# Two graph layers on eight cores: features loaded once and transposed on TensorE, bias rows spread by TensorE, self loops put on the diagonal, both first products ahead of the aggregates

## The chip, the cores and the metric

One Trainium2 chip, 8 cores, one launch. Each core works on two of the sixteen graphs and talks to no other core. The metric is the device time in microseconds (us) of the slowest core. All data are float32; products are made of float32r halves ("hi" and "lo").

## What is computed

Per graph: N = 512 nodes, F = 256 features, adjacency `A` (512x512).

```
Ah = A + I ;  dh = rsqrt(rowsum(Ah)) ;  An = dh * Ah * dh
x  = layernorm(x + relu(An @ x @ kernel + bias))
Xw = x @ Wv + bv ;  sj, si = Xw @ aw ;  S = A * exp(leaky_relu(sj + si + ab))
T  = S / (rowsum(S) + 1e-12)
H  = x @ Wk[0] + (T @ x) @ Wk[1] + (T @ T @ x) @ Wk[2] + bk[0] + bk[1] + bk[2]
x  = layernorm(x + relu(H))
```

## The kernel before

The order of every engine is written out by hand; the engines meet only through semaphores. A graph's 512 rows are four tiles of 128 (NB = 4), its 256 features two blocks of 128 (FB = 2). Each float32 operand is split: ScalarE (ACT) copies it to a float32r `hi`, VectorE (DVE) subtracts to get `lo`, and TensorE (PE) makes three products, hi*hi, lo*hi and hi*lo, per term (`three_passes`, L227 to L234). PSUM has eight banks, handed out by tables (L46 to L55).

The first layer of graph g goes through these steps. The transposed features `xt` come from HBM as an input of their own (L188); they and the kernel weights are split; `xk` = x @ kernel is made on PE (for graph 0 in six sweeps `xk0_*`, L236 to L254, which begin with the first feature block; for graph 1 by `xk1`, L256). The adjacency tiles `at` are split by `high_adj` (L436) and `low_adj` (L610). `degrees` (L262) sums them on PE with a matrix of ones, `pick_degrees` (L615) takes the diagonal of that on DVE (its sum starts at 1.0, for the self loop), and `root_degrees` (L908, GpSimd, called POOL) raises it to -1/2. `high_xkd`, `low_xkd` (L440, L623) scale and split `xk`; `aggregate(g, i)` (L286) is 12 matmuls of 256 columns, for row tile i. The self loop is added apart: ACT's `self_loop` (L447) scales `xk` by dh squared, POOL's `add_loop_bias` (L918) adds the bias, which DMA has spread over 128 partitions (L207), and DVE's `make_h0` (L630) takes the aggregate times dh plus that. Then come `make_r0` (relu and the sum with x, L636), `row_stats`, `moments`, `add_eps`, POOL's `root`, and `norm_x1` (L661); PE transposes the result (`turn_x1`, L303), ACT and DVE split it (`high_x1t`, `low_x1t`, L656), and the second layer's products follow (`x1_w2`, `x1_w10`, `s_v2`, `s_v1`), bound together in the same way. `low_w10` (L947) and `low_w2s` (L952) split weights on POOL; `add_bk` (L957) sums three bias rows there.

What sets the order around the change: SP issues all loads on one queue (L197 to L213). PE's order is warm-up matmuls, `xk0`, `degrees(0, *)`, `score_weights`, three of four `xk1`, `degrees(1, 0)`, `aggregate(0, 0)` and `(0, 1)`, the rest of `degrees(1, *)`, `aggregate(0, 2)`, the last `xk1`, `aggregate(0, 3)`, `aggregate(1, 0)`, `turn_x1(0, 0)` and so on (L383 to L432). ACT's order has `high_adj(1, 0)` and `(1, 1)`, which wait for loads of graph 1, ahead of `high_xkd(0, *)`. DVE's order from `make_h0(0, 0)` on (L768 to L801) is one unbroken list for both graphs.

Of the kernel before, what the change touches and what calls it, by code (L numbers as in the profile page):

```python
# [27 lines left out]
P = 128  # L28
# [4 lines left out]
GRAPHS = 2  # L33
# [4 lines left out]
def graph_layers(nc, x, x_t, adj_t, kern, bias, w2, w1, w0, wv_t, small, bk, out):  # L38
# [7 lines left out]
    XK_BANKS = ((0, 1, 6, 7), (2, 2, 3, 3))  # L46
# [10 lines left out]
    with ExitStack() as ctx:  # L57
# [15 lines left out]
        bias0, bias1 = sb("bias0", [P, F]), sb("bias1", [P, F])  # L73
# [4 lines left out]
        ones = sb("ones", [P, 1])  # L78
# [11 lines left out]
        xt = per_graph(sb, "xt", [P, FB, N])  # L90
# [10 lines left out]
        loop = r1  # L101
        deg1, dh, dh2 = (per_graph(sb, n, [P, NB]) for n in ("deg1", "dh", "dh2"))
# [16 lines left out]
        bk_rep = sb("bk_rep", [P, 3, F])  # L119


        ld_kern = [sem(f"ld_kern{f}") for f in range(FB)]
        ld_wv, ld_w2, ld_w10 = sem("ld_wv"), sem("ld_w2"), sem("ld_w10")
        ld_vectors, ld_bias0, ld_bk = sem("ld_vectors"), sem("ld_bias0"), sem("ld_bk")
        ld_xt = [[sem(f"ld_xt{g}_{f}") for f in range(FB)] for g in range(GRAPHS)]
        ld_at = [[sem(f"ld_at{g}_{j}") for j in range(NB)] for g in range(GRAPHS)]
# [10 lines left out]
        bias1_done = sem("bias1_done")  # L137
# [5 lines left out]
        dh2_done, loop_done, loop_bias_done = (per_graph(sem, n) for n in ("dh2_done", "loop_done", "loop_bias_done"))  # L143
# [29 lines left out]
        def xk_ps(g, i):  # L173
            return bank[XK_BANKS[g][i]][:, half(i)] if g else bank[XK_BANKS[g][i]][:, 0:F]

# [10 lines left out]
        def _(sp):  # L186
            def load_xt(g, f):
                sp.dma_start(xt[g][:, f, :], x_t[g, :, f, :]).then_inc(ld_xt[g][f], 16)  # L188

            def load_at(g):  # L190
                for j in range(NB):
                    sp.dma_start(at[g][:, j, :], adj_t[g, :, j, :]).then_inc(ld_at[g][j], 16)  # L192

# [18 lines left out]
            load_x(1)  # L212
            sp.dma_start(bk_rep[:, :, :], bk.partition_broadcast(P)).then_inc(ld_bk, 16)  # L213
# [12 lines left out]
        def _(pe):  # L226
# [21 lines left out]
            def xk0_hi_lo(f):
                pe.wait_ge(kern_lo_done, f + 1)
                for i in range(NB):  # L250
                    last = pe.matmul(xk_ps(0, i), xt_hi[0][:, f, rows(i)], kern_lo[:, f, :], start=False,
                                     stop=(f == FB - 1))
                    if f == FB - 1:
                        last.then_inc(xk_done[0], 1)  # L254

            def xk1(i):  # L256

                pe.wait_ge(xt_lo_done[1], FB)
                three_passes(xk_ps(1, i), [(xt_hi[1][:, f, rows(i)], xt_lo[1][:, f, rows(i)], kern_hi[:, f, :],
                                            kern_lo[:, f, :]) for f in range(FB)]).then_inc(xk_done[1], 1)  # L260
# [127 lines left out]
            for j in range(NB):  # L388
# [46 lines left out]
        def _(act):  # L435
            def high_adj(g, j):  # L436
                act.wait_ge(ld_at[g][j], 16)
                act.activation(ah_hi[g][:, j, :], at[g][:, j, :], ACT.Copy).then_inc(ah_hi_done[g], 1)  # L438

            def high_xkd(g, i):  # L440

                act.wait_ge(xk_done[g], i + 1 if g == 0 else 2 * (i // 2) + 2)
# [3 lines left out]

            def self_loop(g, i):  # L447
                act.wait_ge(dh2_done[g], 1)

                act.wait_ge(xkd_lo_done[g], i + 1 if g == 0 else 2 * (i // 2) + 2)  # L450
                act.activation(loop[g][:, i, :], xk_ps(g, i), ACT.Copy, scale=dh2[g][:, i:i + 1])\
                   .then_inc(loop_done[g], 1)
# [55 lines left out]
            def load_exp():  # L508

                act.wait_ge(const_done, 2)  # L510
                act.activation(table[:, :], ones[:, :], ACT.Exp)

            def high_kern(f):
                act.wait_ge(ld_kern[f], 16)
                act.activation(kern_hi[:, f, :], kern_raw[:, f, :], ACT.Copy).then_inc(kern_hi_done, 1)
# [30 lines left out]
            for i in range(NB):  # L546
                self_loop(1, i)
# [47 lines left out]
        def _(dve):  # L595
            def high_xt(g, f):
                dve.wait_ge(ld_xt[g][f], 16)
                dve.tensor_copy(xt_hi[g][:, f, :], xt[g][:, f, :]).then_inc(xt_hi_done[g], 1)

            def low_xt(g, f):  # L600
                dve.wait_ge(xt_hi_done[g], f + 1)
                dve.tensor_tensor(xt_lo[g][:, f, :], xt[g][:, f, :], xt_hi[g][:, f, :].bitcast(F32), ALU.subtract)\
                   .then_inc(xt_lo_done[g], 1)

            def low_kern(f):
                dve.wait_ge(kern_hi_done, f + 1)
                dve.tensor_tensor(kern_lo[:, f, :], kern_raw[:, f, :], kern_hi[:, f, :].bitcast(F32), ALU.subtract)\
# [7 lines left out]
            def pick_degrees(g):  # L615
# [14 lines left out]
            def make_h0(g, i):  # L630
                dve.wait_ge(agg_done[g], i + 1)
                dve.wait_ge(loop_bias_done[g], i + 1)
                dve.scalar_tensor_tensor(r0[g][:, i, :], bank[AGG_BANKS[g][i]][:, 0:F], dh[g][:, i:i + 1],  # L633
                                         loop[g][:, i, :], ALU.mult, ALU.add).then_inc(h0_done[g], 1)
# [143 lines left out]
            add_eps(0, 0, 0, 2)  # L778
# [284 lines left out]
```

## Time and profile before

| | us |
|---|---|
| runs, median of 3 | 92.01 |
| lowest, highest | 91.43, 92.31 |
| the profiled execution, its own time | 91.97 |
| its span, slowest core (core 7) | 90.2 |
| spans of its cores | 85.0 to 90.2 |

Page of the profile, busy share of the span: PE 83%, DVE 76%, ACT 50%, POOL 37%. The DMA engines are busy nearly all the time from 2.3 us to about 29 us, and carry 6.03 MB of reads. The span runs from the first to the last instruction; the device time has 1.8 us more. Busy time of matmuls overlaps, so distances between starts say more than durations.

### The profile page before, as it was taken

Reading aid. Unit: us, or ns where it says so; the run is one execution under the profiler, and the core shown is the slowest. Engines: PE = TensorE matmul, PEld = TensorE weight load, DVE = VectorE, ACT = ScalarE, POOL = GpSimd, SP = SyncE. Lnnn points to the kernel's source line nnn. Section 1 sums busy time; section 2 is a strip of 40 time slices with the busy share of each in tenths; the row PEclk is TensorE's granted clock in tenths of the full one; section 3 lists DMA queues with packets and bytes.
Section 4 is the critical chain, followed back from the end, with each engine's and each line's share of the span. In section 5 each row is a group of like instructions: output and inputs, shape, how many; then the busy total and the mean of one; then the engine's idle time right before and its main releaser. Section 6 shows DMA issues by size and latency. Waiting matters only on the chain.

```text
span 90.2 us, 1540 instructions; the slowest of 8 cores (85.0 to 90.2 us)
## 1 busy us (share of the span) xinstructions
PE 75.0 (83%) x492; PEld 68.3 (76%) x492; DVE 68.7 (76%) x199; ACT 45.2 (50%) x91; POOL 33.8 (37%) x54
## 2 busy tenths in 40 slices
PE   3974934999999869719999999999999999999500
PEld 3753612999989749609988879889999999999500
DVE  2074838088349999999699965996999788999950
ACT  6032561299303882002239899999965152037150
POOL 3000002400094971994009433004170058766550
PEclk9999997557999999997599999999999999999998
DMA  0969988996972000000000000000000000000533
GB/s 1 225 148 336 197 218 133 305 200 176 330 292 116 11 0 0 0 0 0 0 0 11 0 0 0 0 0 0 7 4 0 0 4 0 7 0 0 233 116 116
DMA packets 4424, 7.18 MB, mean 80 GB/s; under 512 B 576, under 2 KB 2240, under 8 KB 4416
## 3 DMA queue, kind: packets, MB, share of 16 engines
q1 hardware_dynamic: 4416, 7.08, 28.1%
q8 instruction: 4, 0.07, 0.3%
q14 instruction: 4, 0.03, 0.1%
HBM read 6.03 MB, written 1.05 MB: 79 GB/s over the span
## 4 chain that ended last, share of the span: by engine, by line
PE 49%; DMA 15%; DVE 13%; SPq 10%; issue 5%; POOL 3%; POOLq 1%; ACT 1%; DVEq 0%; ACTq 0%
PE bank L230 16%; PE bank L232 16%; PE bank L231 15%; DMA bias<-in_bias 15%; SPq L192 6%; DVE x L663 5%; SPq L188 2%; DVE r_lo L626 1%; PE bank L311 1%; POOL r L921 1%; DVE r L639 1%; PE bank L349 1%; DVE r L633 1%; SPq L199 1%; SPq L204 1%
## 5 line engine op out<-in xcount | busy, mean ns | idle before, releaser
L230 PE MATMUL bank<-r_hi,m_hi 128*128 128x256 f32 x64 | 18.4, 287 | 0.4 <-DVE r_lo L626 0.4
L232 PE MATMUL bank<-r_hi,m_lo 128*128 128x256 f32 x64 | 18.2, 285 | 0.0
L231 PE MATMUL bank<-r_lo,m_hi 128*128 128x256 f32 x64 | 18.2, 284 | 0.0
L230 PEld LDWEIGHTS bank<-r_hi,m_hi 128*128 128x128 f32 x64 | 12.2, 191 | 0.7 <-issue 0.6
L232 PEld LDWEIGHTS bank<-r_hi,m_lo 128*128 128x128 f32 x64 | 12.3, 192 | 0.0
L231 PEld LDWEIGHTS bank<-r_lo,m_hi 128*128 128x128 f32 x64 | 12.2, 191 | 0.1
L939 POOL TENSOR_TENSOR u<-u,bias 128x256 f32<-128x256 f32 x8 | 7.1, 891 | 12.0 <-ACT u L464 11.9
L927 POOL TENSOR_TENSOR rstd<-var_eps,minus_half 128x1 f32<-128x1 f32 (+1 forms) x12 | 7.2, 599 | 11.8 <-DVE var_eps L653 11.6
L438 ACT ACTIVATE m_hi<-at 128x512 fp32r<-128x512 f32 x8 | 5.1, 632 | 8.4 <-DMA at<-in_adj_t 8.1
L612 DVE TENSOR_TENSOR m_lo<-at,m_hi 128x512 fp32r<-128x512 f32 x8 | 5.5, 690 | 4.8 <-ACT m_hi L438 4.6
L230 PE MATMUL bank<-v_hi,m_hi 128*128 128x258 f32 x32 | 9.1, 283 | 0.0
L232 PE MATMUL bank<-v_hi,m_lo 128*128 128x258 f32 x32 | 9.0, 281 | 0.0
L231 PE MATMUL bank<-v_lo,m_hi 128*128 128x256 f32 x32 | 8.9, 280 | 0.0
L505 ACT ACTIVATE xin<-r,shift,rstd 128x256 f32<-128x256 f32 x7 | 4.0, 596 | 8.6 <-POOL shift L933 8.6
L911 POOL TENSOR_TENSOR dh<-deg,minus_half 128x2 f32<-128x2 f32 x4 | 2.7, 700 | 14.8 <-DVE deg L620 14.8
L921 POOL TENSOR_TENSOR r<-r,bias 128x512 f32<-128x512 f32 x4 | 5.1, 1297 | 7.7 <-DMA bias<-in_bias 7.7
L663 DVE TENSOR_SCALAR x<-r,mean_var,rstd 128x256 f32<-128x256 f32 x8 | 7.4, 974 | 0.0
L683 DVE TENSOR_TENSOR at<-at,e_exp 128x512 f32<-128x512 f32 x8 | 5.9, 736 | 1.3 <-ACT e_exp L486 1.2
L230 PE MATMUL bank<-w_hi,t_hi 128*128 128x512 f32 x16 | 6.5, 409 | 0.0
L645 DVE BATCH_NORM_STATS2 stats<-r 128x6 f32<-128x256 f32 x16 | 6.5, 419 | 0.0
L232 PE MATMUL bank<-w_hi,t_lo 128*128 128x512 f32 x16 | 6.3, 393 | 0.0
L231 PE MATMUL bank<-w_lo,t_hi 128*128 128x512 f32 x16 | 6.2, 391 | 0.0
(97 smaller groups left out, 209.4 us busy)
## 6 DMA issues: line engine op xcount, KB each, us to landing
at<-in_adj_t SPq DMA_DIRECT2D x8, 256.0 KB, 9.3
xt<-in_x_t SPq DMA_DIRECT2D x4, 256.0 KB, 7.0
xin<-in_x SPq DMA_DIRECT2D x2, 512.0 KB, 11.8
e_leaky<-in_w SPq DMA_DIRECT2D x2, 256.0 KB, 10.5
out<-xin SPq DMA_DIRECT2D x1, 512.0 KB, 2.9
out<-xin SPq DMA_DIRECT2D x4, 128.0 KB, 1.9
bk_rep<-in_bk SPq DMA_DIRECT2D x1, 384.0 KB, 8.9
kern_raw<-in_kern SPq DMA_DIRECT2D x2, 128.0 KB, 3.7
```

Of the source, the lines that this page charges most:

```text
L192: sp.dma_start(at[g][:, j, :], adj_t[g, :, j, :]).then_inc(ld_at[g][j], 16)
L230: pe.matmul(dst[:, 0:r_hi.shape[-1]], l_hi, r_hi, start=(start and n == 0), stop=False)
L231: pe.matmul(dst[:, 0:r_lo.shape[-1]], l_hi, r_lo, start=False, stop=False)
L232: last = pe.matmul(dst[:, 0:r_hi.shape[-1]], l_lo, r_hi, start=False, stop=(stop and n == len(terms) - 1))
L438: act.activation(ah_hi[g][:, j, :], at[g][:, j, :], ACT.Copy).then_inc(ah_hi_done[g], 1)
L612: dve.tensor_tensor(ah_lo[g][:, j, :], at[g][:, j, :], ah_hi[g][:, j, :].bitcast(F32), ALU.subtract)\
L645: dve.bn_stats(stats[layer][g][:, i, :], src[:, i, :]).then_inc(stat_done[layer][g], 1)
L663: dve.tensor_scalar(x1[g][:, i, :], r0[g][:, i, :], mean_var[0][g][:, i, 0:1], rstd[0][g][:, i:i + 1], ALU.subtract, ALU.mult).then_inc(x1 ...
L683: dve.tensor_tensor(at[g][:, j, :], at[g][:, j, :], e_exp[:, j, :], ALU.mult).then_inc(s_done[g], 1)
L921: pool.tensor_tensor(loop[g][:, i:i + 2, :], loop[g][:, i:i + 2, :], bias0[:, :].unsqueeze(1).to_broadcast([P, 2, F]), ALU.add)\
L927: pool.tensor_tensor(rstd[layer][g][:, i:i + n], var_eps[layer][g][:, i:i + n], minus_half[:, 0:n], ALU.pow).then_inc(rstd_done[layer][g], n)
L939: pool.tensor_tensor(u10[g][:, i, 1, :], u10[g][:, i, 1, :], bias1[:, :], ALU.add)\
```

## The change

The kernel no longer loads the transposed features. `x` is loaded once per graph and transposed on PE into banks 6 and 7 (`turn_x`), and its split reads PSUM. Adjacency loads are merged (3 for graph 0, 2 for graph 1). The weights `kern` (one load), the bias rows (one row each) and the small vectors are issued by ACT. `make_biases` spreads the rows over the partitions with four float32 matmuls of one row; ACT copies the result out. The self loop is added to the diagonal block of each adjacency tile by POOL before the tile is split, and the diagonal block is put back later; `self_loop`, `square_roots`, `add_loop_bias` and `add_bk` go. All of `xk` for graph 0 now stands ahead of `degrees(0, 0)`, all of graph 1's ahead of `aggregate(0, 0)`; six more warm-up matmuls stand between `degrees(0, 1)` and `degrees(0, 2)`.

```diff
-    XK_BANKS = ((0, 1, 6, 7), (2, 2, 3, 3))
+    XK_BANKS = ((0, 0, 1, 1), (2, 2, 3, 3))
+    XT_BANKS = (6, 7)
+    BIAS_BANK = 4
...
+        at_loads = ((slice(0, 2), slice(2, 3), slice(3, 4)), (slice(0, 2), slice(2, 4)))
@@ SP
-            load_xt(0, 0)
-            for f in range(FB):
-                sp.dma_start(kern_raw[:, f, :], kern[:, f, :]).then_inc(ld_kern[f], 16)
-            load_xt(0, 1)
+            load_x(0)
             load_at(0)
-            load_xt(1, 0)
-            load_xt(1, 1)
-            sp.dma_start(vectors[:, :], small).then_inc(ld_vectors, 16)
+            load_x(1)
             sp.dma_start(wv_t_raw, wv_t).then_inc(ld_wv, 16)
             load_at(1)
-            sp.dma_start(bias0[:, :], bias.partition_broadcast(P)).then_inc(ld_bias0, 16)
-            load_x(0)
...
-            load_x(1)
-            sp.dma_start(bk_rep[:, :, :], bk.partition_broadcast(P)).then_inc(ld_bk, 16)
@@ PE
+            def make_biases():
+                pe.wait_ge(const_done, 5)
+                pe.wait_ge(ld_bias0, 16)
+                pe.wait_ge(ld_bk, 16)
+                ps = bank[BIAS_BANK]
+                pe.matmul(ps[:, 0:F], ones[0:1, :], bias_row[:, :], start=True, stop=True)
+                for k in range(3):
+                    last = pe.matmul(ps[:, F:2 * F], ones[0:1, :], bk_row[:, k, :], start=(k == 0), stop=(k == 2))
+                last.then_inc(biases_done, 1)
+            def turn_x(g):
+                pe.wait_ge(const_done, 5)
+                pe.wait_ge(ld_x[g], 16)
+                for f in range(FB):
+                    if g == 1:
+                        pe.wait_ge(xt_lo_done[0], f + 1)
+                    for i in range(NB):
+                        last = pe.transpose(bank[XT_BANKS[f]][:, rows(i)], xin[g][:, i, rows(f)], ident[:, :])
+                    last.then_inc(xt_done[g], 1)
+            def xk(g, i):
+                pe.wait_ge(xt_lo_done[g], FB)
+                pe.wait_ge(kern_lo_done, 1)
+                three_passes(...)
...
-            warm_up_clock()
-            for f in range(FB):
-                xk0_hi_hi(f)
-                xk0_lo_hi(f)
-                xk0_hi_lo(f)
-            for j in range(NB):
-                degrees(0, j)
+            warm_up_clock(WARM_UPS)
+            make_biases()
+            turn_x(0)
+            for i in range(NB):
+                xk(0, i)
+            degrees(0, 0)
+            degrees(0, 1)
+            warm_up_clock(6)
+            degrees(0, 2)
+            degrees(0, 3)
+            turn_x(1)
             score_weights()
-            for i in range(3):
-                xk1(i)
-            degrees(1, 0)
+            for i in range(NB):
+                xk(1, i)
             aggregate(0, 0)
             aggregate(0, 1)
-            for j in range(1, NB):
+            for j in range(NB):
                 degrees(1, j)
             aggregate(0, 2)
-            xk1(3)
             aggregate(0, 3)
@@ ACT (high_adj waits for loop_added; new order)
+            act.dma_start(kern_raw[:, :, :], kern).then_inc(ld_kern, 16)
+            act.dma_start(bias_row[:, :], bias.unsqueeze(0)).then_inc(ld_bias0, 16)
+            act.dma_start(bk_row[:, :, :], bk.unsqueeze(0)).then_inc(ld_bk, 16)
+            act.dma_start(vectors[:, :], small).then_inc(ld_vectors, 16)
             load_exp()
+            take_biases()
+            high_kern()
+            high_xt(0, 0)
+            high_xt(0, 1)
             for j in range(NB):
                 high_adj(0, j)
             high_xt(1, 0)
             high_xt(1, 1)
-            high_adj(1, 0)
-            high_adj(1, 1)
-            for i in range(NB):
-                high_xkd(0, i)
-            self_loop(0, 0)
...
+            high_xkd(0, 0)
+            high_xkd(0, 1)
+            high_xkd(0, 2)
+            high_xkd(0, 3)
+            for j in range(NB):
+                high_adj(1, j)
             high_w2s()
             for i in range(NB):
                 high_xkd(1, i)
-            for i in range(NB):
-                self_loop(1, i)
@@ DVE
             for j in range(NB):
                 low_adj(0, j)
+            pick_degrees(0)
             low_xt(1, 0)
             low_xt(1, 1)
-            pick_degrees(0)
-            low_adj(1, 0)
             take_score_weights()
             sum_score_bias()
             for i in range(NB):
                 low_xkd(0, i)
-            for j in range(1, NB):
+            for j in range(NB):
                 low_adj(1, j)
             make_h0(0, 0)
+            make_r0(0, 0)
+            row_stats(0, 0, 0)
             make_h0(0, 1)
-            make_r0(0, 0)
             make_r0(0, 1)
-            pick_degrees(1)
-            row_stats(0, 0, 0)
             row_stats(0, 0, 1)
             moments(0, 0, 0)
             moments(0, 0, 1)
+            add_eps(0, 0, 0, 2)
+            pick_degrees(1)
             make_h0(0, 2)
-            add_eps(0, 0, 0, 2)
@@ POOL
+            def add_loop(g, j):
+                pool.wait_ge(ld_at[g][load_of_at[g][j]], 16)
+                pool.tensor_copy(diag[g][:, j, :], at[g][:, j, rows(j)]).then_inc(diag_kept[g], 1)
+                pool.wait_ge(const_done, 5)
+                pool.wait_ge(diag_kept[g], j + 1)
+                pool.tensor_tensor(at[g][:, j, rows(j)], at[g][:, j, rows(j)], ident[:, :], ALU.add)\
+                    .then_inc(loop_added[g], 1)
+            def take_loop_back(g, j):
+                pool.wait_ge(ah_lo_done[g], j + 1)
+                pool.tensor_copy(at[g][:, j, rows(j)], diag[g][:, j, :]).then_inc(diag_back[g], 1)
...
             set_constants()
+            for j in range(NB):
+                add_loop(0, j)
             root_degrees(0, 0)
             root_degrees(0, 2)
-            square_roots(0)
-            add_loop_bias(0, 0)
-            add_loop_bias(0, 2)
+            for j in range(NB):
+                add_loop(1, j)
+            for j in range(NB):
+                take_loop_back(0, j)
+            root(0, 0, 0, 2)
             root_degrees(1, 0)
             root_degrees(1, 2)
-            square_roots(1)
-            root(0, 0, 0, 2)
             low_w2s()
-            add_loop_bias(1, 0)
             root(0, 0, 2, 2)
-            add_loop_bias(1, 2)
+            for j in range(NB):
+                take_loop_back(1, j)
             low_w10()
-            add_bk(1)
-            add_bk(2)
```

## Rows read from the trace of the kernel before

**Rows 1.** Spans and granted clock of the cores

```profile
core 0: 85.0 us, clock 0.984
...
core 7: 90.2 us, clock 0.940
```

**Rows 2.** Waits, core 7: engine line waited for: us, times, longest

```profile
POOL r L921 <- DMA bias<-in_bias: 7.7, 1, 7.7
...
PE bank L311 <- DVE x L663: 3.3, 3, 1.9
```

**Rows 3.** Windows, core 7: length, busy per engine (instructions), granted clock, DMA share, GB/s

```profile
10.00:15.00 5.00, 2.73 (x12) 1.29 (x10) 3.45 (x8) 2.31 (x4) 0.00 (x0) 0.96 0.86 194
15.00:22.00 7.00, 6.55 (x32) 6.51 (x33) 3.88 (x16) 4.14 (x10) 1.58 (x3) 0.54 0.87 216
...
35.00:40.40 5.40, 3.02 (x24) 2.62 (x23) 5.29 (x9) 0.00 (x0) 4.58 (x4) 1.00 0.00 0
40.40:53.00 12.60, 12.58 (x70) 11.19 (x71) 11.68 (x35) 7.33 (x15) 4.35 (x6) 0.86 0.01 2
```

**Rows 4.** Timeline of DVE, core 7: start, us, instruction [idle before <- releaser]

```profile
7.94 0.43 DVE L598 CAST t_hi<-xt 128x512 fp32r<-128x512 f32 x1 [1.55 <-DMA xt<-in_x_t]
...
13.33 1.33 DVE L602 TENSOR_TENSOR t_lo<-xt,t_hi 128x512 fp32r<-128x512 f32 x2
...
25.97 0.88 DVE L633 SCALAR_TENSOR_TENSOR r<-bank,dh,r 128x256 f32<-128x256 f32 x2 [2.67 <-POOL r L921]
...
31.57 1.89 DVE L663 TENSOR_SCALAR x<-r,mean_var,rstd 128x256 f32<-128x256 f32 x2
...
36.58 3.69 DVE L663 TENSOR_SCALAR x<-r,mean_var,rstd 128x256 f32<-128x256 f32 x2
...
40.59 1.43 DVE L639 SCALAR_TENSOR_TENSOR r<-r,xin 128x256 f32<-128x256 f32 x2
...
42.27 0.67 DVE L658 TENSOR_TENSOR t_lo<-bank,t_hi 128x512 fp32r<-128x512 f32 x1
```

**Rows 5.** Timeline of POOL, core 7

```profile
0.72 0.20 POOL L967 MEMSET ident<- 128x128 f32 x1 [0.29 <-POOLq L1030]
...
28.33 1.35 POOL L911 TENSOR_TENSOR dh<-deg,minus_half 128x2 f32<-128x2 f32 x2 [1.21 <-DVE deg L620]
...
31.98 1.32 POOL L921 TENSOR_TENSOR r<-r,bias 128x512 f32<-128x512 f32 x1
...
37.73 2.39 POOL L949 TENSOR_TENSOR w_lo<-e_leaky,w_hi 128x1024 fp32r<-128x1024 f32 x1
...
40.93 0.80 POOL L963 TENSOR_TENSOR bias<-bias,bk_rep 128x256 f32<-128x256 f32 x1
```

**Rows 6.** Timeline of ACT, core 7

```profile
17.56 1.37 ACT L438 ACTIVATE m_hi<-at 128x512 fp32r<-128x512 f32 x2 [3.62 <-DMA at<-in_adj_t]
...
29.12 1.57 ACT L444 ACTIVATE r_hi<-bank,dh 128x256 fp32r<-128x256 f32 x4 [1.29 <-POOL dh L911]
```

**Rows 7.** Timeline of PE, core 7

```profile
15.45 1.86 PE L282 MATMUL bank<-vectors,e_exp 128*128 128x2 f32 x8 [1.19 <-DMA e_exp<-in_wv_t]
...
19.45 0.41 PE L230 MATMUL bank<-kern_hi,t_hi 128*128 128x256 f32 x1
19.66 0.41 PE L231 MATMUL bank<-kern_lo,t_hi 128*128 128x256 f32 x1
...
25.08 0.39 PE L268 MATMUL bank<-m_hi,ones_r 128*128 128x512 f32 x1
25.31 0.39 PE L269 MATMUL bank<-m_lo,ones_r 128*128 128x512 f32 x1
...
27.89 0.28 PE L230 MATMUL bank<-kern_hi,t_hi 128*128 128x256 f32 x1
28.02 0.29 PE L231 MATMUL bank<-kern_lo,t_hi 128*128 128x256 f32 x1
...
50.34 1.03 PE L311 MATMUL bank<-ident,x 128*128 128x128 f32 x8
```

More of the change, by code:

```diff
@@ L100, in graph_layers @@
         r1 = per_graph(sb, "r1", [P, NB, F])
-        loop = r1
-        deg1, dh, dh2 = (per_graph(sb, n, [P, NB]) for n in ("deg1", "dh", "dh2"))
+        diag = per_graph(sb, "diag", [P, NB, P])
+        deg1, dh = per_graph(sb, "deg1", [P, NB]), per_graph(sb, "dh", [P, NB])
         score = per_graph(sb, "score", [P, NB, 2])
@@ L118, in graph_layers @@
         w10_raw = e_leaky[:, 0:2, :]
-        bk_rep = sb("bk_rep", [P, 3, F])
-        ld_kern = [sem(f"ld_kern{f}") for f in range(FB)]
+        ld_kern = sem("ld_kern")
         ld_wv, ld_w2, ld_w10 = sem("ld_wv"), sem("ld_w2"), sem("ld_w10")
         ld_vectors, ld_bias0, ld_bk = sem("ld_vectors"), sem("ld_bias0"), sem("ld_bk")
-        ld_xt = [[sem(f"ld_xt{g}_{f}") for f in range(FB)] for g in range(GRAPHS)]
-        ld_at = [[sem(f"ld_at{g}_{j}") for j in range(NB)] for g in range(GRAPHS)]
+        at_loads = ((slice(0, 2), slice(2, 3), slice(3, 4)), (slice(0, 2), slice(2, 4)))
+        load_of_at = ((0, 0, 1, 2), (0, 0, 1, 1))
+        ld_at = [[sem(f"ld_at{g}_{n}") for n in range(len(at_loads[g]))] for g in range(GRAPHS)]
         ld_x = per_graph(sem, "ld_x")
@@ L173, in xk_ps @@
         def xk_ps(g, i):
-            return bank[XK_BANKS[g][i]][:, half(i)] if g else bank[XK_BANKS[g][i]][:, 0:F]
+            return bank[XK_BANKS[g][i]][:, half(i)]
         def turned(g, h):
@@ L248, in xk0_hi_lo @@
[L248 to L260, printed above, removed]
+            def make_biases():
[7 more added lines that the diff above has]
+                last.then_inc(biases_done, 1)
@@ new lines, in turn_x @@
+            def turn_x(g):
[10 more added lines that the diff above has]
+                pe.wait_ge(kern_lo_done, 1)
+                three_passes(xk_ps(g, i), [(xt_hi[g][:, f, rows(i)], xt_lo[g][:, f, rows(i)], kern_hi[:, f, :],
+                                            kern_lo[:, f, :]) for f in range(FB)]).then_inc(xk_done[g], 1)
@@ L262, in degrees @@
             def degrees(g, j):
-                if g == 1 and j == 0:
-                    pe.wait_ge(score_w_taken, 2)
+                if j == 0:
+                    pe.wait_ge(*((score_w_taken, 2) if g == 1 else (biases_taken, 1)))
                 pe.wait_ge(const_done, 5)
@@ L445, in high_xkd @@
                    .then_inc(xkd_hi_done[g], 1)
[L447 to L452, printed above, removed]
             def high_x1t(g, h):
@@ L498, in high_xt, with take_biases @@
             def high_xt(g, f):
-                act.wait_ge(ld_xt[g][f], 16)
-                act.activation(xt_hi[g][:, f, :], xt[g][:, f, :], ACT.Copy).then_inc(xt_hi_done[g], 1)
+                act.wait_ge(xt_done[g], f + 1)
+                act.activation(xt_hi[g][:, f, :], bank[XT_BANKS[f]][:, :], ACT.Copy).then_inc(xt_hi_done[g], 1)
+            def take_biases():
+                act.wait_ge(biases_done, 1)
+                act.activation(biases[:, :, :].rearrange("p k f -> p (k f)"), bank[BIAS_BANK][:, :], ACT.Copy)\
+                   .then_inc(biases_taken, 1)
             def norm_out(g, i):
@@ L510, in load_exp, with high_kern @@
                 act.wait_ge(const_done, 2)
[L511 to L515, printed above, removed]
+                act.activation(table[:, :], ones[:, 0:1], ACT.Exp)
+            def high_kern():
+                act.wait_ge(ld_kern, 16)
+                act.activation(kern_hi[:, :, :], kern_raw[:, :, :], ACT.Copy).then_inc(kern_hi_done, 1)
             def high_w10():
@@ L545, in _ @@
                 high_xkd(1, i)
-            for i in range(NB):
-                self_loop(1, i)
             high_w10()
@@ L631, in make_h0 @@
                 dve.wait_ge(agg_done[g], i + 1)
[L632 removed]
+                dve.wait_ge(biases_taken, 1)
                 dve.scalar_tensor_tensor(r0[g][:, i, :], bank[AGG_BANKS[g][i]][:, 0:F], dh[g][:, i:i + 1],
[L634 removed]
+                                         biases[:, 0, :], ALU.mult, ALU.add).then_inc(h0_done[g], 1)
             def make_r0(g, i):
@@ L749, in _ @@
             set_constants()
-            high_xt(0, 0)
+            low_kern()
             low_xt(0, 0)
-            low_kern(0)
-            low_kern(1)
-            high_xt(0, 1)
             low_xt(0, 1)
```

88 lines of the change are left out of this document (25 added, 63 removed).

## The prediction, made before the changed kernel ran

> **What bounds the kernel now.** I read the cores first. Their spans run from 85.0 us at a granted clock of 0.984 to 90.2 at 0.940 [rows 1], so something that differs from core to core is worth 5 us. The waits and the windows of the slowest core then cut its span in three. (1) The head, to the first `make_h0` on DVE at 25.97: DMA is 0.86 busy, POOL sits 7.7 us for the spread bias [rows 2], and that wait is what holds `make_h0` [rows 4]; PE is granted 0.54 of its clock from 15 to 22 us [rows 3], after it had been busy for only 2.73 of the 5 us before. (2) The middle, 25.97 to the end of `low_x1t(0, 1)` at 42.94 (42.27 + 0.67) [rows 4], 17.0 us in which DVE has hardly a gap while PE idles (3.02 of 5.4 us busy between 35 and 40.4 [rows 3]) and waits 3.3 us for `norm_x1` [rows 2]. (3) The rest, 42.94 to 90.2 = 47.3 us, where PE is the bound (12.58 of 12.6 us busy [rows 3]); the change touches nothing there but one POOL stage. So: span = start of `make_h0(0, 0)` + middle + 47.3. Check: 26.0 + 17.0 + 47.3 = 90.3.
>
> **The head, removed.** The transposed features (1.0 MB) and the spread bias rows go. But in SP's queue the bytes that stand ahead of graph 1's last adjacency tile stay what they were: before, 1.0 MB of `xt`, 0.25 of `kern`, 0.25 of `wv_t`, 2.1 of adjacency; after, the same with `x` in the place of `xt`. The saving lies behind them and pays only through the bias wait (at most the 2.67 us that DVE stood before 25.97 [rows 4]). ACT no longer has graph 1's adjacency (3.62 us of waiting at 17.56 [rows 6]) ahead of `high_xkd(0, *)`.
>
> **The head, step by step.** Before, the first three quarters of a megabyte had landed at 7.94 [rows 4]; after, `kern` goes in parallel on ACT's queue, packets are larger, so I take `x` at about 7.0 (5.5 to 8). Behind `kern` come the bias rows, about 5.8. PE does nothing of use until then.
> - `make_biases`: four float32 matmuls of 256 columns, a kind that no row shows. From below 0.12 us each, as float32r of 256 columns (27.89 to 28.02 [rows 7]), 0.5 in all; a transpose of 128 float32 columns takes about 0.12 (eight in 1.03 [rows 7]), so 256 columns 0.24; from above twice the half-clock pitch of float32r, 0.42, so 1.7 in all. I take 1.7, as the transpose row shows float32 columns already at twice the price of float32r before the full product is made.
> - Eight transposes 0.9; the first block is done at 7.5 + 0.45. ACT: `take_biases` 0.6 (it starts at 7.6), `high_kern`, two `high_xt`, each 512 columns wide at 0.6 to 0.7 (two in 1.37 [rows 6]): done at about 10.1. DVE behind: `low_xt` 0.67 each (1.33 for two [rows 4]). `xk(0, 0)` may start at about 10.8.
> - `xk(0)`: 24 matmuls at 0.12 = 2.9 us, or at 0.21 (19.45 to 19.66 [rows 7]) = 5.1 at half clock. Between the end of the warm-up at 4.9 and 10.8, PE has 2.6 us of work. In rows 3 a stretch with PE half idle was followed by one at half clock, so I count most of `xk(0)` at half: 4.6. It ends at 15.4.
> - The self loop on POOL, a copy and an addition of 128x128 per tile: no such row. The 128x128 memset took 0.20, the 128x256 addition 0.80 [rows 5]; so between 0.4 and 1.6 us a tile, and I take 0.8. For graph 0 all of it is over by 14 and hides behind `xk(0)`. If `xk(0)` ran at full clock, it would still be hidden.
> - `degrees(0, *)` eight matmuls at 0.23 (25.08 to 25.31 [rows 7]) = 1.8, and six warm-ups between them, 1.4: the degrees are done at 18.7. The warm-ups buy clock and cost 1.4 us on the path.
> - From there (D): `pick_degrees` and POOL's two powers (1.35 [rows 5]) end at D + 2.1. PE: `turn_x(1)` 0.9, `score_weights` 1.4 to 2.6 (eight in 1.7 at half clock [rows 7]), `xk(1)` 2.9, `aggregate(0, 0)` 1.4: D + 6.8. ACT: `high_xt(1)` 1.2, then `high_xkd(0)` 1.57 [rows 6] to D + 3.2. DVE: `low_xt(1)`, the score vectors, `low_xkd(0)` 1.6 to D + 4.6, then four `low_adj(1)` at 0.6 to D + 7.1; these read two SBUF operands while POOL adds and removes diagonals, +0.4. POOL reaches `add_loop(1, *)` only after its powers, D + 2.1 to D + 5.3, and `high_adj(1, 3)` ends at D + 5.9: just hidden.
> So `make_h0(0, 0)` starts at D + 7.5 = 26.2. Before 25.97: the head gains nothing on this core. What was a wait for DMA is now a chain of TensorE, ACT and DVE work that starts late; PE's work before `aggregate(0, 0)` grew by `turn_x`, `make_biases`, the last `xk1` and six warm-ups.
>
> **The middle.** In the old trace DVE stands still whenever POOL holds a large operation. Two `norm_x1` take 1.89 and 3.69 [rows 4], each ending as POOL's 1.32 and 2.39 operations end (33.30 and 40.12 [rows 5]), where two alone take some 0.85; two `make_r0` take 1.43 [rows 4] in place of 0.8 across POOL's 0.80 [rows 5]. That is 1.0 + 2.8 + 0.6 = 4.4 us of stalls. After, `add_loop_bias` and `add_bk` are gone. `take_loop_back(1, *)` (four short copies) stands where `norm_x1(0, 2)` and `(0, 3)` fall due, so these stall some 0.4. But `low_w10` (2.39 [rows 5]) comes right behind, onto `make_r0(1, 0)` and `(1, 1)`, and I let it stall them 2.2. New waits: `root_degrees(1)` stands behind `root(0, 0, 0, 2)` and `pick_degrees(1)` behind `add_eps`, so DVE idles about 0.8 at `low_xkd(1)`. Sum: 17.0 - 4.4 + 2.6 + 0.8 = 16.0, and 0.3 for four `degrees(1)` in the place of three: 16.3. The bounds are 14.1 (`low_w10` falls beside operations that don't stall) and 17.2.
>
> The Trainium skill ("SBUF — State Buffer", "SBUF: two separate sides") says that the pair of ports shared by VectorE and GpSimd is an exclusive lock, and that a VectorE operation with two SBUF inputs contends as well as a fast one-input mode. By that rule `low_w10` stalls `make_r0`, as the 1.43 us row agrees; were only the one-input operations stopped, the middle would be 14.1 and the sum below 2.2 lower. For `make_biases` "FP8 and Floating Point Precision" counts four passes for true float32; by it, as an estimate, four times 0.12 for each of the four, 1.9 in all.
>
> **Sum.** 26.2 + 16.3 + 47.3 = 89.8 us of span. The profiled execution has 91.97 for 90.2, 1.8 outside the span; so 91.6, beside a median of 92.01. About 1% is what a measurement of this kernel can tell from no change: 91.1 to 92.9 counts as no change.
>
> **Rivals.**
> - B, the head is shorter than I say. If PE keeps its full clock (`xk(0)` 2.9, not 4.6) and the bias matmuls take 0.5, D is 15.8, `make_h0` starts at 23.3 and the time is 88.7; with the clock alone 89.9, and where `low_w10` also finds immune operations, 86.5. For it: core 0 had 0.984 of clock and 85.0 us [rows 1] with the same code, and the new order of ACT no longer hangs on late loads. Against it: PE's idle 5.9 us after the warm-up, of which it can fill 2.6, is more than what went ahead of the half clock in rows 3.
> - C, a second stretch at half clock, which ends on the other side. `turn_x(1)` and `score_weights` stand together at D, and the 2-column matmuls of the latter were themselves made at half clock in rows 7. If the clock falls there or has not recovered by then, the six warm-ups, half the degrees, `score_weights`, `xk(1)` and `aggregate(0, 0)` take 0.21 in the place of 0.12: up to 1.2 + 1.1 + 2.2 + 1.1 = 5.6, of which I count half, +2.8: 94.4. It decides as soon as PE's path (D + 6.8) passes DVE's (D + 7.5), that is after 0.7 us. For it: only the slowest of eight cores counts, and each has its own clock. Against it: PE has work without a break from 10.8 on.
> - That the loads saved don't matter, as argued, is part of my forecast.
>
> **Chances.** My forecast 0.42, B 0.30, C 0.28. My forecast alone spans 90.6 to 92.6. The range, with parts of B and C: 88.4 to 94.6. Faster by over 1%: B and a quarter of my own case, 0.40. Within 1%: 0.28. Slower by over 1%: 0.32.
>
> **What would show each step.** Right: `xk(0, 0)` starts near 10.8 with a granted clock of half about it; `make_h0(0, 0)` starts at 26 on the slow cores and with no DMA as releaser, with spans of the cores closer together than 5.2 us; both late `norm_x1` together under 1.5 us, and a long `make_r0` that ends with `low_w10`; middle near 16.3. Wrong: `make_h0(0, 0)` before 24 on the slowest core (B), or a second window near 0.5 of clock between 18 and 28 us (C); a copy on POOL over 1 us, which would put the self loops on the path; or a last part that isn't 47 us, which would mean that PE's bound there isn't what I took it for.

## The result, and where the prediction missed

| | median, us | lowest to highest | before, same chip | ratio, 95% |
|---|---|---|---|---|
| the changed kernel | 97.34 | 96.34 to 97.83 | 92.16 | 1.054 [1.047, 1.062] |
| the same again, with its profile | 97.18 | 96.53 to 97.81 | 92.06 | 1.058 [1.048, 1.067] |

Slower by over 5%, where 91.6 us was predicted, with 94.6 as the upper end. Medians and ranges, here and below, are of all executions, while a ratio compares only fast ones, since some executions of every kernel ran a few per cent longer at a lower granted clock. One execution of the first row (273.53 us, TensorE working some three times slower on every core) is left out of its range and ratio, though not of its median (96.84 without it), and since it was the profiled one, all rows here are from the second.

**Where the time went.** The prediction cut the span in head, middle and rest; so do I, on the slowest core, now core 5:

| core 5, us | predicted | measured | difference |
|---|---|---|---|
| head, to `make_h0(0, 0)` | 26.2 | 32.83 | +6.6 |
| middle, to the end of `low_x1t(0, 1)` | 16.3 | 16.0 | -0.3 |
| rest | 47.3 | 46.2 | -1.1 |
| span | 89.8 | 95.1 | +5.3 |

The whole miss is in the head, and more than all of it. Spans and clocks of the cores, to be held against [rows 1]:

```profile
core 4: 90.9 us, clock 0.925
core 5: 95.1 us, clock 0.920
```

The fastest core is now as slow as the slowest was. The waits of core 5:

```profile
ACT biases L488 <- PE bank L235: 9.2, 1, 9.2
...
POOL diag L899 <- DMA at<-in_adj_t: 7.5, 1, 7.5
```

Its windows (columns as in [rows 3]):

```profile
5.00:10.00 5.00, 0.65 (x2) 0.50 (x2) 0.00 (x0) 0.00 (x0) 0.57 (x2) 0.82 0.87 208
10.00:15.00 5.00, 5.00 (x16) 3.57 (x14) 0.62 (x2) 1.65 (x3) 2.22 (x7) 0.50 1.04 303
15.00:20.00 5.00, 3.59 (x17) 3.49 (x17) 3.77 (x7) 2.67 (x5) 0.00 (x0) 0.50 0.54 193
20.00:25.00 5.00, 5.00 (x24) 4.42 (x23) 0.00 (x0) 0.00 (x0) 0.00 (x0) 0.81 0.00 0
25.00:32.83 7.83, 7.49 (x65) 7.32 (x64) 7.23 (x21) 5.58 (x11) 6.28 (x13) 1.00 0.01 2
```

From 5 to 10 us TensorE is busy for 0.65 us and every other compute engine hardly more. Half clock follows for over 12 us (9.45 to 21.79 by the pitches below), where [rows 3] had it from 15 to 22. It covers the bias matmuls, the transposes and all of `xk(0)`. After that the clock is full.

TensorE's timeline shows what it waited for, and at what pitch it then ran (start, us, instruction, count [idle before, releaser]):

```profile
9.45 1.19 PE L233 MATMUL bank<-bias_row,ones 1*128 1x256 f32 x2 [4.35 <-DMA bk_row<-in_bk]
10.43 2.76 PE L235 MATMUL bank<-bk_row,ones 1*128 1x256 f32 x6
13.12 1.97 PE L246 MATMUL bank<-ident,xin 128*128 128x128 f32 x8
16.51 0.58 PE L221 MATMUL bank<-kern_hi,t_hi 128*128 128x256 f32 x1 [1.41 <-DVE t_lo L587]
...
21.79 0.44 PE L262 MATMUL bank<-m_hi,ones_r 128*128 128x512 f32 x1
...
22.77 1.55 PE L370 MATMUL bank<-warm_up 128*128 128x512 f32 x6
...
25.09 1.04 PE L246 MATMUL bank<-ident,xin 128*128 128x128 f32 x8
```

Read the starts. The bias rows, 4 KB in all, land at 9.45, and TensorE has stood for them for 4.35 us. A float32 matmul of one row is two instructions here, so the four are eight; with them TensorE needs 3.67 us (9.45 to 13.12). The chain through ACT and DVE to `xk(0, 0)` takes 3.4, `xk(0)` 5.3, degrees with warm-ups 3.3, and from there to `make_h0` 7.7. On DVE's timeline (to be held against [rows 4]):

```profile
16.37 2.49 DVE L597 TENSOR_TENSOR m_lo<-at,m_hi 128x512 fp32r<-128x512 f32 x4
...
29.70 3.21 DVE L597 TENSOR_TENSOR m_lo<-at,m_hi 128x512 fp32r<-128x512 f32 x4
32.83 0.47 DVE L618 SCALAR_TENSOR_TENSOR r<-bank,dh,biases 128x256 f32<-128x256 f32 x1
...
40.08 0.72 DVE L648 TENSOR_SCALAR x<-r,mean_var,rstd 128x256 f32<-128x256 f32 x2
...
43.92 0.73 DVE L648 TENSOR_SCALAR x<-r,mean_var,rstd 128x256 f32<-128x256 f32 x2
...
44.96 2.97 DVE L624 SCALAR_TENSOR_TENSOR r<-r,xin 128x256 f32<-128x256 f32 x2
...
48.19 0.67 DVE L643 TENSOR_TENSOR t_lo<-bank,t_hi 128x512 fp32r<-128x512 f32 x1
```

and on POOL's (against [rows 5]):

```profile
9.27 0.29 POOL L899 COPY diag<-at 128x128 f32<-128x128 f32 x1 [7.49 <-DMA at<-in_adj_t]
9.72 0.45 POOL L902 TENSOR_TENSOR at<-at,ident 128x128 f32<-128x128 f32 x1 [0.15 <-POOL diag L899]
...
45.01 2.64 POOL L934 TENSOR_TENSOR w_lo<-e_leaky,w_hi 128x1024 fp32r<-128x1024 f32 x1
```

Here the middle went nearly as forecast. The two pairs of `norm_x1` fell from 1.89 and 3.69 [rows 4] to 0.72 and 0.73. In their place `make_r0(1, *)` (L624) takes 2.97 us, ending 0.3 after `low_w10`. A self loop costs POOL 0.29 + 0.45 of busy time a tile, hidden for graph 0.

### The profile page after: what moved, and what is told of

It reads as the page before. It is cut to its first block, busy times and chain, and to the rows that moved or that the text cites. A ratio compares the mean times of both kernels' runs of the same rounds, so it can differ in the third digit from the quotient of the medians.

```text
span 271.7 us, 1612 instructions; the slowest of 8 cores (258.9 to 271.7 us)
## 1 busy us (share of the span) xinstructions
PE 263.5 (97%) x522; PEld 221.0 (81%) x522; DVE 63.7 (23%) x196; ACT 44.0 (16%) x85; POOL 32.4 (12%) x70
## 4 chain that ended last, share of the span: by engine, by line
PE 97%; DVE 1%; POOL 0%; ACT 0%; issue 0%; POOLq 0%
PE bank L221 25%; PE bank L222 25%; PE bank L223 24%; PE bank L370 6%; PE bank L246 3%; PE bank L235 3%; PE bank L262 2%; PE bank L263 2%; PE bank L300 2%; PE bank L276 2%; PE bank L338 1%; PE bank L233 1%; DVE t_lo L587 0%; ACT t_hi L484 0%; POOL rstd L912 0%
## 5 line engine op out<-in xcount | busy, mean ns | idle before, releaser
L222 PE MATMUL bank<-r_lo,m_hi 128*128 128x256 f32 x64 | 44.3, 692 | 0.0
L221 PE MATMUL bank<-r_hi,m_hi 128*128 128x256 f32 x64 | 44.0, 687 | 0.0
L223 PE MATMUL bank<-r_hi,m_lo 128*128 128x256 f32 x64 | 44.0, 687 | 0.0
L221 PEld LDWEIGHTS bank<-r_hi,m_hi 128*128 128x128 f32 x64 | 37.7, 590 | 0.6 <-issue 0.4
L223 PEld LDWEIGHTS bank<-r_hi,m_lo 128*128 128x128 f32 x64 | 38.2, 597 | 0.0
L222 PEld LDWEIGHTS bank<-r_lo,m_hi 128*128 128x128 f32 x64 | 37.7, 590 | 0.4 <-issue 0.4
L222 PEld LDWEIGHTS bank<-v_lo,m_hi 128*128 128x128 f32 x32 | 17.7, 554 | 0.4 <-issue 0.4
L221 PEld LDWEIGHTS bank<-v_hi,m_hi 128*128 128x128 f32 x32 | 17.6, 549 | 0.4 <-issue 0.4
L223 PEld LDWEIGHTS bank<-v_hi,m_lo 128*128 128x128 f32 x32 | 17.7, 554 | 0.0
L370 PE MATMUL bank<-warm_up 128*128 128x512 f32 x14 | 16.3, 1434 | 1.4 <-DVE warm_up L730 1.4
L221 PEld LDWEIGHTS bank<-kern_hi,t_hi 128*128 128x128 f32 x16 | 10.5, 653 | 2.6 <-DVE t_lo L587 2.6
L222 PE MATMUL bank<-kern_lo,t_hi 128*128 128x256 f32 x16 | 11.7, 734 | 0.0
```

The lines of the kernel that those rows point to most:

```text
L221: pe.matmul(dst[:, 0:r_hi.shape[-1]], l_hi, r_hi, start=(start and n == 0), stop=False)
L222: pe.matmul(dst[:, 0:r_lo.shape[-1]], l_hi, r_lo, start=False, stop=False)
L223: last = pe.matmul(dst[:, 0:r_hi.shape[-1]], l_lo, r_hi, start=False, stop=(stop and n == len(terms) - 1))
```

## Experiments

Letters in the expectations: H, M and R put the loss in head, middle or rest. Q blames the place of the bias rows in ACT's queue (Q2: of the kernel weights too), T the TensorE work that was added, C the clock, P the port that DVE and POOL share. Kernels a, b and c ran on a chip per letter.

| kernel | median, us (range) | ratio to before, 95% |
|---|---|---|
| a1_no_second_warm_up | 96.05 (95.90 to 96.51) | 1.047 [1.039, 1.055] |
| b1_bias_rows_first | 94.00 (93.52 to 94.35) | 1.024 [1.017, 1.032] |
| b2_biases_behind_xk | 95.55 (94.08 to 95.88) | none |
| b3_clock_kept | 92.56 (91.88 to 94.98) | 1.008 [1.002, 1.013] |
| b4_early_w10 | 95.44 (94.97 to 101.17) | 1.039 [1.031, 1.047] |
| c1_kern_on_sp | 92.62 (92.31 to 92.96) | 1.018 [1.008, 1.029] |
| c2_clock_kept_too | 90.75 (90.49 to 90.87) | 0.996 [0.993, 1.000] |
| c3_all_three | 90.59 (89.37 to 92.43) | 0.985 [0.975, 0.995] |

### The changed kernel again, and without its second warm-up

```diff
-            warm_up_clock(6)
```

> The changed kernel itself, unaltered, to get a second profiled execution of it: in the first one TensorE made one matmul of 256 columns every 0.42 us from first to last (span 271.7 us), so it can't be laid beside the profile of before. Theory H (the head): the 5% stand ahead of make_h0(0, 0), which starts at 30 us or later on the slowest core instead of 26, because TensorE starts the first product late and at half clock; the middle is 16 to 17 us and the rest 47. Rival M (the middle): make_h0(0, 0) starts at 26 to 27 as forecast and the middle is 20 us or more, by VectorE stalled under GpSimd. Rival R (the rest): both are as forecast and the rest is over 50 us, by TensorE's granted clock. All three expect 96 to 98 us.

> The changed kernel without the six warm-up matmuls between degrees(0, 1) and degrees(0, 2). Theory H: these stand on the path, so the time falls by 1.4 us at full clock to 2.6 at half, if the clock doesn't fall for lack of them; if they keep the clock, the granted clock between 15 and 25 us falls and the time stays or rises by up to 2. Rivals M and R: no change within 0.5%.

The first is the table above: H. Without the six warm-ups the median is 1.1 us lower, a little under the 1.4 that H expected; in the trace of the change they held TensorE for 1.4 us (22.77 to 24.16). They stand on the path and buy nothing on core 5: the four matmuls of the degrees ahead of them already take 0.98 us (21.79 to 22.77), 0.24 each, which is full clock.

### Bias rows first in ACT's queue

```diff
-            act.dma_start(kern_raw[:, :, :], kern).then_inc(ld_kern, 16)
             act.dma_start(bias_row[:, :], bias.unsqueeze(0)).then_inc(ld_bias0, 16)
             act.dma_start(bk_row[:, :, :], bk.unsqueeze(0)).then_inc(ld_bk, 16)
+            act.dma_start(kern_raw[:, :, :], kern).then_inc(ld_kern, 16)
```

> The changed kernel with ACT issuing the two bias rows ahead of kern in place of behind it. Theory Q (the queue): the rows landed at 7.7 to 9.5 us because they stood behind kern, while x was there at 5.2 to 6.1; ahead of it they land by about 4, make_biases starts at about 5 right behind the warm-up and at full clock (1.7 us in place of 3.7), and the first xk starts 3.5 to 5 us earlier: the time falls by 3.5 to 5.5 us, to 92 to 93.7. Rival T (TensorE's own work): the rows are late whatever their place, as small loads beside full queues, or the half clock comes all the same; then the time falls by under 1.5 us.

3.2 us less than the change, between T (under 1.5) and the 3.5 to 5.5 that Q expected, and much nearer to Q. From the timeline of all engines, core 7, the slowest:

```profile
5.19 0.87 PE L233 MATMUL bank<-bias_row,ones 1*128 1x256 f32 x2
...
5.90 1.45 PE L235 MATMUL bank<-bk_row,ones 1*128 1x256 f32 x6
...
7.29 1.09 PE L246 MATMUL bank<-ident,xin 128*128 128x128 f32 x8
...
10.87 0.63 ACT L504 ACTIVATE kern_hi<-kern_raw 128x512 fp32r<-128x512 f32 x1 [2.88 <-DMA kern_raw<-in_kern]
...
13.47 0.58 PE L221 MATMUL bank<-kern_hi,t_hi 128*128 128x256 f32 x1 [5.10 <-DVE t_lo L587]
```

The rows are there with the warm-up's end and the biases take 2.1 us. But the gap only moved: the kernel weights, now behind the rows, land 9.4 us after their issue where they had taken 5.5 on this core, and TensorE stands 5.1 us ahead of `xk(0)`, which again runs at half clock. Cores 0 and 6 had no such gap: their weights landed 6.9 and 6.8 us after issue, but they made the biases and transposes at half pitch and began `xk(0)` at 12.2. So Q holds for 3.2 us and is not all.

### Bias matmuls behind `xk(0)`

```diff
-            make_biases()
             turn_x(0)
             for i in range(NB):
                 xk(0, i)
+            make_biases()
```

(and `take_biases` behind `high_adj(0, 3)`.)

> The changed kernel with make_biases behind xk(0, 3) on TensorE and take_biases behind high_adj(0, 3) on ACT; the bias rows are loaded as late as before. Theory Q: what cost was the place at the head of TensorE's order, so turn_x(0) starts at 5.2 to 6.1 and xk(0, 0) at 9 to 10 in place of 13.4 to 16.5; the bias matmuls still cost 1.7 to 3.5 us further down, so the time falls by 3 to 5 us. Rival T: the bias matmuls as such cost, wherever they stand, and the half clock of xk(0) remains: the time falls by under 2 us.

`xk(0)` starts at 7.7 to 10.9, six microseconds earlier than in the change, but the median falls by 1.6 only: `make_h0(0, 0)` starts anywhere from 25.5 to 31.8, and on most cores TensorE falls to half clock again between 15 and 20 us. Just ahead of that it waits 0.7 to 2.1 us for ACT's `take_biases`, which this same edit had put behind `high_adj(0, 3)`, so the version brings a wait of its own. Its median lies with T (under 2 us), its fastest execution, 94.08, with Q; with executions as uneven as that I take only this from it: an early start alone is not kept.

### TensorE kept busy

```diff
-            warm_up_clock(WARM_UPS)
+            warm_up_clock(WARM_UPS + 18)
             make_biases()
             turn_x(0)
+            warm_up_clock(8)
...
-            warm_up_clock(6)
```

> The changed kernel with 18 more warm-up matmuls ahead of make_biases (they end at about 7.1 us), eight between turn_x(0) and xk(0, 0), and none between the degrees. The wait for the bias rows stays. Theory C (the clock is a term of its own): with full clock make_biases takes 1.7 in place of 3.7 us, xk(0) 2.9 in place of 5.2, the transposes 0.9 in place of 1.7, and the six warm-ups are gone: the time falls by 4 to 6.5 us, and the granted clock of 8 to 22 us is 1.0. Rival: the clock falls all the same in the wait for the split, and the time falls by 0 to 1.5 us.

4.6 us less than the change, without moving a load. The 26 opening warm-ups last until 9.1 to 10.2 us, as their first ones run at half pitch, and not until 7.1. Core 0, which kept its clock, and then core 5, which didn't:

```profile
9.79 0.69 PE L233 MATMUL bank<-bias_row,ones 1*128 1x256 f32 x2
10.33 1.45 PE L235 MATMUL bank<-bk_row,ones 1*128 1x256 f32 x6
11.71 1.09 PE L246 MATMUL bank<-ident,xin 128*128 128x128 f32 x8
12.56 2.09 PE L370 MATMUL bank<-warm_up 128*128 128x512 f32 x8
14.92 0.38 PE L221 MATMUL bank<-kern_hi,t_hi 128*128 128x256 f32 x1 [0.27 <-DVE t_lo L587]
```

```profile
10.39 0.67 PE L233 MATMUL bank<-bias_row,ones 1*128 1x256 f32 x2 [1.28 <-DMA bk_row<-in_bk]
10.90 2.22 PE L235 MATMUL bank<-bk_row,ones 1*128 1x256 f32 x6
13.05 1.97 PE L246 MATMUL bank<-ident,xin 128*128 128x128 f32 x8
14.67 3.75 PE L370 MATMUL bank<-warm_up 128*128 128x512 f32 x8
18.23 0.30 PE L221 MATMUL bank<-kern_hi,t_hi 128*128 128x256 f32 x1
```

Six cores look like the first, with spans of 89.3 to 90.1; cores 3 and 5 like the second, 92.5 and 92.9. These two are also the only ones whose warm-ups ended before the rows were there, so that TensorE idled, for 0.96 and 1.28 us; on the other six it had no gap, and none fell. In the eight executions of 91.88 to 93.04 us no core has a span over 91.2. So C holds. a1 is the fair base, as it also lacks the six warm-ups: against it the clock is worth 3.5 us of the median (96.05 to 92.56), about as much as b1's 3.2, and the two are not told apart in size.

Eight true float32 instructions took 1.9 us at full clock (9.79 to 11.71), 0.24 each. The Trainium skill ("FP8 and Floating Point Precision", "TensorE Precision Notes") counts four passes for true float32. At 0.12 us a pass of 256 columns [rows 7] that gives, as an estimate, 1.9 for the four products, and the trace agrees.

### `low_w10` moved ahead

`high_w10` goes behind `high_adj(0, 3)` on ACT, `low_w10` behind `add_loop(0, 3)` on POOL:

```diff
             for j in range(NB):
                 add_loop(0, j)
+            low_w10()
             root_degrees(0, 0)
...
                 take_loop_back(1, j)
-            low_w10()
```

> The changed kernel with high_w10 and low_w10 moved up: ACT does the first behind high_adj(0, 3), GpSimd the second behind add_loop(0, 3), where both sit idle. Theory P (the port): make_r0(1, 0) and (1, 1) take 0.74 us together in place of 2.97, the middle (make_h0(0, 0) to the end of low_x1t(0, 1)) falls from 16.0 to 13.9 us, and the time falls by 1.5 to 2.3 us. Rival: TensorE then becomes the limit in the middle, or the head grows because ACT waits for the w10 loads ahead of high_xt(1, 0), and the time falls by under 0.7 us.

The same two operations as at 44.96 above, on the same core:

```profile
44.72 0.75 DVE L624 SCALAR_TENSOR_TENSOR r<-r,xin 128x256 f32<-128x256 f32 x2
...
45.82 0.69 DVE L643 TENSOR_TENSOR t_lo<-bank,t_hi 128x512 fp32r<-128x512 f32 x1
```

0.75 where it was 2.97; the middle is 13.9 in the place of 16.0, the median 1.7 lower. P holds, and the stall was the 2.2 us that the prediction gave it. By the Trainium skill ("SBUF — State Buffer", "SBUF: two separate sides") a VectorE operation with two SBUF inputs shuts a GpSimd operation that reads SBUF out, or waits for it; the 2.97 and the 0.75 agree.

### Kernel weights on SP's queue, then the clock, then all three

c1: ACT issues the bias rows and vectors alone, and SP `kern` right behind `x(0)`:

```diff
             load_x(0)
+            sp.dma_start(kern_raw[:, :, :], kern).then_inc(ld_kern, 16)
             load_at(0)
```

> The changed kernel with kern issued by SP right behind x(0), so that ACT's queue holds only the bias rows and the small vectors. Theory Q2 (the second load on ACT's queue is the one that comes late: the bias rows behind kern at 7.7 to 9.5 us, kern behind the bias rows at up to 10.9): bias rows at about 5 and kern at 7 to 8, the first xk starts at 10.3 to 11.3 on all cores, and the time is 92 to 93.2 us, 1 to 2 us below the kernel with only the bias rows first (94.0). Rival: the wait for kern in that kernel was HBM or the DMA engines being full, so kern comes at 9 to 10 here as well and the time is that kernel's within 0.5 us.

`xk(0, 0)` starts at 10.3 to 10.5 on four cores and at 12.2 to 12.8 on the others, where b1 had 11.9 to 13.5 and Q2 expected 10.3 to 11.3 on all. The time is in the range that Q2 gave, but by the ratios c1 and b1 are not told apart. Nothing waits long for DMA any more, yet core 4 has this:

```profile
5.69 1.19 PE L234 MATMUL bank<-bias_row,ones 1*128 1x256 f32 x2 [0.47 <-DMA bk_row<-in_bk]
6.67 2.76 PE L236 MATMUL bank<-bk_row,ones 1*128 1x256 f32 x6
9.37 1.97 PE L247 MATMUL bank<-ident,xin 128*128 128x128 f32 x8
12.75 0.58 PE L222 MATMUL bank<-kern_hi,t_hi 128*128 128x256 f32 x1 [1.41 <-DVE t_lo L587]
```

It is at half pitch from the first useful matmul on, after 0.47 us of idling; cores 1, 3 and 6 are so without any. The opening warm-ups belong to this: on these four cores all eight together take 3.78 us, where the six between the degrees took 1.55 at full clock, so TensorE had not yet risen to full clock when they ended. c2 adds to c1 the eight warm-ups behind `turn_x(0)` and drops the six of the degrees:

> The kernel before this one (kern issued by SP), with the six warm-up matmuls taken from between the degrees and eight put between turn_x(0) and xk(0, 0), where TensorE only waits for the split. Theory C: TensorE then has no idle time over 1.5 us from 1.4 us on, xk(0) takes 2.9 us in place of 5.1, the 1.4 us of warm-ups on the path are gone, and the time falls by 2.5 to 3.5 us more, to 89 to 90.5. Rival: the clock still falls at half of the cores, and as the slowest counts, the fall is under 1.5 us.

1.9 us less than c1 on the same chip, ranges apart, where 2.5 to 3.5 was expected: within 1% of the kernel before. Four cores still began at half pitch, and there the eight warm-ups themselves took 3.3 to 3.8 us. On cores 1 and 4 the clock fell in the midst of these warm-ups, on core 4 with no gap in TensorE's work; only cores 2 and 5 kept it. Core 4, then core 2:

```profile
7.88 3.48 PE L371 MATMUL bank<-warm_up 128*128 128x512 f32 x8
```

```profile
7.92 2.09 PE L371 MATMUL bank<-warm_up 128*128 128x512 f32 x8
```

c3 adds b4's move to c2, with the loads of `w1` and `w0` ahead of graph 1's adjacency:

> The same, and high_w10 and low_w10 moved up as before, with the loads of w1 and w0 ahead of graph 1's adjacency. Theory P: the middle falls by 2.1 us again and the time is 1.3 to 2.1 us below the kernel without this, 87.5 to 89, and below the kernel before by 3 to 5%. Rival: with a shorter head the adjacency of graph 1 now comes too late, and the gain is under 0.7 us.

The middle is 13.9 again, but the median moves by 0.2 only. c3's executions fall into two groups, 89.37 to 89.97 and 91.20 to 92.43, three each; the first group, on which the ratio rests, lies 0.5 to 1.5 us below all ten of c2. So about 1 us of the 2.1 is kept, between what P (1.3 to 2.1) and the rival (under 0.7) gave. On core 0 TensorE idles later:

```profile
33.28 0.36 PE L222 MATMUL bank<-r_hi,m_hi 128*128 128x256 f32 x1 [2.16 <-DVE r_lo L611]
```

and on DVE, ahead of `make_h0`:

```profile
26.28 0.79 DVE L597 TENSOR_TENSOR m_lo<-at,m_hi 128x512 fp32r<-128x512 f32 x1 [1.01 <-ACT m_hi L430]
26.99 0.47 DVE L618 SCALAR_TENSOR_TENSOR r<-bank,dh,biases 128x256 f32<-128x256 f32 x1
```

`high_adj(1, *)` has to wait for POOL's `add_loop(1, *)`, which comes only after the powers. The prediction called that just hidden; here it costs 1.0 us. A larger delay is ahead of it. ACT and POOL of the same core:

```profile
16.17 1.06 ACT L509 ACTIVATE w_hi<-e_leaky 128x1024 fp32r<-128x1024 f32 x1 [2.32 <-DMA e_leaky<-in_w]
```

```profile
17.31 2.35 POOL L934 TENSOR_TENSOR w_lo<-e_leaky,w_hi 128x1024 fp32r<-128x1024 f32 x1 [4.12 <-ACT w_hi L509]
19.62 1.38 POOL L893 TENSOR_TENSOR dh<-deg,minus_half 128x2 f32<-128x2 f32 x2
```

With the shorter head, DVE has picked the degrees by 16.4, but POOL raises them only at 19.62, as the moved `low_w10` stands in front, waiting for a split that waits for its loads; in b4, with its long head, POOL was through with it 2.9 us before it was asked for the powers. `make_h0(0, 0)` starts 11.7 us after the degrees here (15.27 to 26.99), 7.7 in the change. c3 is the only version clearly below the kernel before: 1.5% faster, 0.5 to 2.5; c2's interval lies just below it too (0.03 to 0.7%).

## Why the prediction was wrong

- **Landing of the bias rows: the step that failed.** "Behind `kern` come the bias rows, about 5.8", taken with no row for a second load on a second queue. They came at 9.45: 3.65 us. b1 shows that their place behind `kern` did it. It shows more: put behind the two rows, `kern` itself came late (6.8 to 9.4 us after issue over the cores, 4.6 to 6.7 in the change). That it is the second load as such that suffers is not shown: in b1 the second row stood behind the first and was there by 5.5.
- **`make_biases`: mis-sized, and by the clock.** 1.7 forecast, 3.67 measured, 1.9 at full clock (b3). Two things are wrong in the term. The 0.42 us a matmul, meant as an upper bound with the half clock in it, took true float32 at twice the price of float32r; it is four times, 0.48 at full clock and 0.92 at half. And the half clock was put over `xk(0)` alone. I reckoned with 2.6 us of work between the warm-up and 10.8, while TensorE did nothing at all for 4.35. This and the first step go together: all eight cores idled for the rows, and all made the transposes that follow at half pitch, while in b3 the clock stayed where the gap was filled. +2.0.
- **Transposes to `xk(0, 0)`**: 3.3 forecast, 3.4 measured. **`xk(0)`**: 4.6 forecast, 5.3 measured, +0.7, all of it at half clock. **Degrees and warm-ups**: 3.3 and 3.3, and the warm-ups did cost what was said. **From the degrees on**: 7.5 forecast, 7.7 measured. The sum 3.65 + 2.0 + 0.1 + 0.7 + 0.2 is the 6.6 us of the head.
- **The self loop** was taken at 0.8 us a tile; it is 0.83 from start to start, and hidden for graph 0. For graph 1 the four `low_adj` took 3.21 on DVE against 2.49 for graph 0, 0.3 more than I had added.
- **The middle**: 16.3 forecast, 16.0 measured. `make_r0` was stalled by 2.2 as forecast; `norm_x1` was not stalled at all (0.4 forecast), and DVE was idle for 1.1 at `low_xkd(1)` (0.8 forecast).
- **The rest** was 1.1 us shorter than the 47.3 I carried over from core 7. That figure held a stretch of core 7's at a granted clock of 0.86 [rows 3]; core 1 of the same old execution, at 1.00 there, has 46.2, as core 5 has now.
- **Rivals.** C had the right side, with a time (94.4) 2.8 us short, and the wrong place: after the degrees the clock was full. What decided was the first stretch at half clock, begun earlier and longer, which no case had priced together with a late load. B's full clock came true in b3, on the six cores that kept it, but `make_h0(0, 0)` starts at 26.9 to 27.8 there and not at 23.3, as the biases begin at 9.3 to 10.2 only. The argument that the loads saved don't pay was not tested: no version isolates them.
- **The range** held no term for the new queue. A load that no row of the old trace showed was taken at a single value, where it needed bounds, and the wait of the engine in front of it was left at nothing.

What stays open: why some cores rise to full clock later than the eight opening warm-ups last (b1, c1, c2), and why two cores of c2 fell while TensorE was busy, so that extra warm-ups there are a cost; idle time ahead of the fall is thus not the whole account of the clock. Open too is how much of the old kernel's 2.67 us bias wait [rows 4] would be gained by an earlier bias load alone, which wasn't tried, nor was moving `take_loop_back(0, *)` out of the way of `low_adj(1, *)`.

## What to carry to other kernels

Before small rows are put at the head of an in-order engine, ask behind which load they stand: here TensorE stood 4.35 us for 4 KB behind 256 KB, and the clock took some 3.5 more (b3 against a1). An idle stretch of TensorE near the start is to be priced twice, once as the wait and once as half speed on what follows; filling it with matmuls that wait for nothing gained those 3.5 us without moving a single load. And warm-ups pay only where TensorE would stand idle anyway: the six between the degrees stood on the path and cost 1.1. And work moved into an engine's idle time must be looked at again when the head changes: `low_w10` was free in b4 and delayed the powers by some 3 us in c3.

## What the runs showed of the hardware

- 256 KB at the head of ACT's queue, beside a full SP queue, landed 4.6 to 6.7 us after issue over the eight cores (the change); behind 4 KB in two loads 6.8 to 9.4 (b1); on SP's queue behind 512 KB 3.5 to 5.7 (c1).
- In b3 the two cores on which TensorE idled for 0.96 and 1.28 us fell to half clock at about 11 us, and the six without a gap did not. In c2 two cores fell at about 8.5 us with a gap of 0.39 us or none. With the same code, then, cores differ in clock.
- The granted clock that the profile lists can mislead early in a span. Core 6 of c2 is listed at 1.00 from 5 to 10 us:

```profile
5.00:10.00 5.00, 5.00 (x15) 3.63 (x15) 0.00 (x0) 1.04 (x2) 0.84 (x3) 1.00 0.87 237
```

  while its timeline has the eight bias instructions start at 5.15 and the next work at 8.86, 3.7 us for what core 2 does in 1.9:

```profile
5.15 1.22 PE L234 MATMUL bank<-bias_row,ones 1*128 1x256 f32 x2
6.17 2.76 PE L236 MATMUL bank<-bk_row,ones 1*128 1x256 f32 x6
8.86 1.97 PE L247 MATMUL bank<-ident,xin 128*128 128x128 f32 x8
```

  Where the two disagree, the distances between starts are to be believed.
